# Values of two diagonal steps in one block of matmuls, with a third buffer of probabilities

**Trace summary.** The page is one execution under the profiler, slowest core; times in us unless marked ns, Lnnn a source line. Parts: engine busy times, 40 slices in busy tenths (PEclk is TensorE's granted clock), DMA queues, the critical chain, the costliest instruction groups (busy, mean ns, idle before and its releaser), DMA issues.

```text
span 1359.4 us, 27297 instructions
## 1 busy us (share of the span) xinstructions
PE 1299.2 (96%) x8036; PEld 657.4 (48%) x8036; DVE 1106.9 (81%) x2677; ACT 813.8 (60%) x1761; POOL 226.9 (17%) x314
## 2 busy tenths in 40 slices
PE   6799999999997999989999999999999999999998
PEld 4577777777774333333333333343333333334337
DVE  7979998989887799678878878988878887898603
ACT  2454454444442766766766676676666666666782
POOL 4634344444440000000000000000000000000002
PEclk9999999999998999999999999999999999999999
DMA  6022221211110700710340070070042026000003
GB/s 220 12 56 43 59 59 44 51 36 35 36 36 20 90 2 2 84 14 2 45 54 2 6 95 2 2 94 5 3 64 36 2 28 71 3 2 2 1 1 124
DMA packets 74492, 52.47 MB, mean 39 GB/s; under 512 B 54398, under 2 KB 68502, under 8 KB 74350
## 3 DMA queue, kind: packets, MB, share of 16 engines
q1 hardware_dynamic: 74350, 50.69, 21.7%
HBM read 33.51 MB, written 16.78 MB: 37 GB/s over the span
## 4 chain that ended last, share of the span: by engine, by line
PE 82%; DVE 8%; DMA 4%; issue 3%; ACT 2%; POOL 1%; SPq 0%; DVEq 0%; ACTq 0%; POOLq 0%
PE bank L862 18%; PE bank L814 17%; PE bank L843 15%; PE bank L691 10%; PE bank L723 6%; DMA arena<-neg_rows 4%; PE bank L684 4%; PE bank L925 2%; PE bank L676 2%; DVE chunk_max L1244 2%; PE bank L846 2%; PE bank L717 1%; ACT arena L1075 1%; DVE bank L1249 1%; PE bank L831 1%
## 5 line engine op out<-in xcount | busy, mean ns | idle before, releaser
L1075 ACT ACTIVATE arena<-bank 128x512 f32<-128x512 f32 (+3 forms) x1280 | 590.9, 543 | 269.2 <-PE bank L843 146.7
L1244 DVE TENSOR_REDUCE chunk_max<-bank 128x1 f32<-128x512 f32 x768 | 504.3, 685 | 70.3 <-PE bank L814 64.8
L814 PE MATMUL bank<-arena 99*128 99x512 bf16 (+3 forms) x1212 | 424.7, 355 | 8.8 <-DVE chunk_max L1249 5.7
L843 PE MATMUL bank<-arena 102*128 102x512 bf16 (+3 forms) x1280 | 409.4, 351 | 17.0 <-DMA arena<-neg_rows 10.7
L862 PE MATMUL bank<-arena 128*32 128x512 f32 (+3 forms) x2560 | 303.5, 546 | 1.6 <-ACT o_t L1085 1.5
L814 PEld LDWEIGHTS bank<-arena 99*128 99x128 bf16 x1212 | 115.7, 97 | 330.8 <-DVE chunk_max L1244 161.8
L1249 DVE CUSTOM_DVE_ANT_0 bank<-bank,mask_row 128x128 f32<-128x128 f32 (+3 forms) x512 | 249.5, 496 | 26.4 <-PE bank L814 22.6
L843 PEld LDWEIGHTS bank<-arena 102*128 102x128 bf16 x1280 | 124.9, 98 | 108.6 <-ACT arena L1075 37.5
L547 POOL CAST neg_parts<-neg_max 128x16 bf16<-128x16 f32 x32 | 9.5, 297 | 823.5 <-DVE neg_max L1263 823.5
L846 PE MATMUL bank<-mask_col,ident_b 128*128 128x128 bf16 x512 | 105.1, 221 | 0.0
L723 PE MATMUL bank<-wd_t,arena 128*128 128x256 f32 x384 | 91.2, 385 | 0.9 <-ACT arena L1021 0.9
(11 more groups left out here) (126 smaller groups left out, 1290.9 us busy)
## 6 DMA issues: line engine op xcount, KB each, us to landing
arena<-qk_scratch SPq DMA_DIRECT2D x84, 256.0 KB
qk_scratch<-arena SPq DMA_DIRECT2D x96, 128.0 KB, 2.2
out_dram<-x_all SPq DMA_DIRECT2D x8, 512.0 KB, 2.9
arena<-qk_scratch SPq DMA_DIRECT2D x48, 64.0 KB, 3.0
x_all<-in_L_attn_x_dram SPq DMA_DIRECT2D x1, 2304.0 KB, 14.5
x_all<-in_L_attn_x_dram SPq DMA_DIRECT2D x1, 1536.0 KB, 10.0
arena<-neg_rows SPq DMA_DIRECT2D x96, 4.0 KB
arena<-alibi_dram SPq DMA_DIRECT2D x8, 96.0 KB
```

The lines of the kernel that those rows point to most:

```text
L814: nc.tensor.matmul(ring_ps[slot][:, 0:keys], q_t[i][0:ROWS_MAX, h, t * P:(t + 1) * P], k_t[i][0:ROWS_MAX, h, c * GROUP:c * GROUP + keys], ...
L843: last = nc.tensor.matmul(score_ps[h][:, off:GROUP], k_t[i][0:ROWS_EXP, h, kb * P:(kb + 1) * P], q_t[i][0:ROWS_EXP, h, g * GROUP + off:(g ...
L1075: nc.scalar.activation(probs[step % 2][:, h, off:GROUP], score_ps[h][:, off:GROUP], ACT.Exp).then_inc(exped, 1)
L1244: V.tensor_reduce(dst, scores[:, 0:keys], AX.X, ALU.max).then_inc(taken, 1)
```

**Timings so far.**

- time, median of 3 runs: 1358.78 us (1358.66 to 1358.86)
- the profiled execution: its time, its span: 1361.15 us, 1359.4 us
- TensorE matmul busy: 1299.2 us (96%)
- VectorE busy: 1106.9 us (81%)
- ScalarE busy: 813.8 us (60%)
- chain that ended last: TensorE 82%, VectorE 8%, DMA 4%
- of it values (L862), max matmuls (L814), scores (L843): 18%, 17%, 15%

**Computes.**

```python
s = einsum('bhqd,bhkd->bhqk', q, k) / sqrt(16) + slopes * (i - j) + mask   # mask: -inf above the diagonal
p = softmax(s, axis=-1)
o = einsum('bhqk,bhkd->bhqd', p, v)
```

**Patch.** In the four diagonal steps of a group, TensorE leaves out the value block of the first and of the third, and does it right before that of the second and of the fourth. The probabilities get a third buffer, which lies where the first stage has its gate and up weights; a small search gives every step its buffer.

```diff
+HELD = [i for i, (g, kb) in enumerate(STEPS) if kb >= TPG * g and (kb - TPG * g) % 2 == 0]
+
+def prob_slots():
+    slots = []
+    def free(i, slot):
+        open_steps = [i - 1] + ([i - 2] if i - 2 in HELD else [])
+        if i == NSTEP - 1 and slot == slots[0]:
+            return False
+        if i == NSTEP - 2 and NSTEP - 2 in HELD and slot == slots[0]:
+            return False
+        return all(j < 0 or slots[j] != slot for j in open_steps)
...
+PROB_BUFFERS = 3
+PROB_SLOT = prob_slots()
...
-        wg_t = sb("wg_t", [P, EC, HIDDEN])
-        wu_t = sb("wu_t", [P, EC, HIDDEN])
+        w_gate_up = sb("w_gate_up", [P, 2 * EC * HIDDEN])
+        wg_t, wu_t = (w_gate_up[:, j * EC * HIDDEN:(j + 1) * EC * HIDDEN].rearrange("p (c n) -> p c n", c=EC) for j in range(2))
...
         probs = [take(HPU * GROUP).rearrange("p (h n) -> p h n", h=HPU) for _ in range(2)]
+        probs.append(w_gate_up[:, 0:HPU * GROUP].rearrange("p (h n) -> p h n", h=HPU))
...
                 for h in range(HPU):
-                    last = nc.tensor.matmul(val_ps[h * VW:(h + 1) * VW, off:GROUP], v_u[i][:, kb, h, :], probs[step % 2][:, h, off:GROUP],
+                    last = nc.tensor.matmul(val_ps[h * VW:(h + 1) * VW, off:GROUP], v_u[i][:, kb, h, :], probs[PROB_SLOT[step]][:, h, off:GROUP],
...
                     for h in range(HPU + 1):
-                        if h == HPU:
+                        if h == HPU and step in HELD:
+                            pass
+                        elif h == HPU:
+                            if step - 1 in HELD:
+                                weigh_values(n, i, step - 1)
                             weigh_values(n, i, step)
...
-                    nc.scalar.activation(probs[step % 2][:, h, off:GROUP], score_ps[h][:, off:GROUP], ACT.Exp).then_inc(exped, 1)
+                    nc.scalar.activation(probs[PROB_SLOT[step]][:, h, off:GROUP], score_ps[h][:, off:GROUP], ACT.Exp).then_inc(exped, 1)
```

More of the change, by code:

```diff
@@ L129, in unit_plan, with extend @@
     return out
+HELD = [i for i, (g, kb) in enumerate(STEPS) if kb >= TPG * g and (kb - TPG * g) % 2 == 0]
[8 more added lines that the diff above has]
+        return all(j < 0 or slots[j] != slot for j in open_steps)
+    def extend():
+        if len(slots) == NSTEP:
+            return True
+        for slot in range(PROB_BUFFERS):
+            if free(len(slots), slot):
+                slots.append(slot)
+                if extend():
+                    return True
+                slots.pop()
+        return False
+    assert extend()
+    return slots
+PROB_BUFFERS = 3
+PROB_SLOT = prob_slots()
 def flat(plan):
```

**Outcome.** Change in run time: +0.41%.

| | before | after |
|---|---|---|
| time, median of 11 runs | 1358.86 us (1357.67 to 1363.57) | 1365.70 us (1362.73 to 1368.78) |
| ratio | | 1.0041, 95% interval 1.0028 to 1.0055 |
| the profiled execution: its time, its span | 1361.15 us, 1359.4 us | 1368.26 us, 1366.5 us |
| TensorE matmul busy | 1299.2 us | 1294.6 us |
| VectorE busy | 1106.9 us | 1102.5 us |

The kernel is slower, by 0.41%, though TensorE is busy for 4.6 us less. The attention stage starts at nearly the same place in both traces (its first score matmul 0.3 us later after the change), so what the profiled execution lost came in that stage.

A forecast was written before the change was run, and what follows sets the result against it. The prediction took TensorE to set the attention stage's pace, with 82% of the chain of waits. Second pairs give 7.4 us and first pairs about 3 us, together 10.4 us, so 1348.4 us, between 1342 and 1356.5 us.

The forecast's parts named there:

- 3 us from the pairs made of a group's first and second diagonal step: Attention stage, blocks of 512 and 384 columns merged: about 3 us saved in all, after waits for VectorE.
- 7.4 us from those of the third and fourth: Attention stage, merged value blocks of the third and fourth diagonal steps: 7.4 us saved in all.
- The cost of a block: Value blocks on TensorE: entry and exit together cost 0.23 us a block; 64 fewer blocks save 14.7 us.
- it waits a few tenths of a us on the first pair: First pair of each group: TensorE fills three max-matmul banks faster than VectorE drains them, waiting a few tenths of a us.
- the strongest way to the other side: Three banks fill and starve, 0.5 us per first pair: 16 us lost against 14.7 won, near 1360; slower by over 0.2%: 0.11.
- all other work stays: Whole kernel: only 14.7 us of block switches leave TensorE, nearly all on the path; all other work stays.
- the second pair is short and should give its whole 0.23 us: Third and fourth diagonal steps of each group: each merged pair saves its full 0.23 us, 7.4 us in all.

**Why the prediction was wrong.**

The prediction was 1348.4 us, faster by 10.4 us, with a range of 1342 to 1356.5 us; the kernel took 1365.7 us against 1358.86 us before, slower by 0.41%. The cost that it wanted to save is real, but both terms of its sum failed: 3 us from the pairs made of a group's first and second diagonal step, the first pairs, and 7.4 us from those of the third and fourth, the second pairs.

**The cost of a block was right.** It said that every value block, the value matmuls of one step, costs 0.23 us beyond its columns for entry and exit, which merging saves. With the VectorE reduces cut to half their columns, so that nothing else waits, the first pair of diagonal steps in groups 1 and 3 became 0.24 us shorter by merging. The Trainium skill's page "TensorEngine Tiling (Array Packing)", section Key Properties, says that changing the tiling mode drains TensorE; the value matmuls use 32 columns of the array and all others around them 128, and the measured 0.23 to 0.24 us agree with a drain, though no run here separates it from other costs of the switch.

**The main cause: the first pairs lose instead of giving 3 us, most of it because VectorE does not empty the three banks of the max matmuls, whose results it reduces, fast enough.** The step that failed is "it waits a few tenths of a us on the first pair", sized at about 0.14 us a pair. With only the first and second diagonal steps merged, the kernel took 0.56% (interval 0.34 to 0.77%) more than before, which is 7.6 us. In its trace the attention stage is 8.8 us longer: 5.6 us lie in the first pairs of groups 1 to 3, 2.1 us in those of group 0 and the starts of the units, and 1.0 us at steps 11 to 13, where TensorE waits for transfers. In the six units of the loop the pairs of groups 1, 2 and 3 cost 0.07, 0.14 and 0.20 us each. Against a saving of 0.23 us, the wait is therefore 0.3 to 0.43 us a pair. TensorE sends max matmuls for two steps with no value block between, VectorE needs 685 ns for each 512 columns, and the second of two max matmuls finds no free bank. Making the reduces take 423 ns, in the kernel before and in the one with the first pairs alone, turned the pairs of groups 1 and 3 into gains of 0.24 us, and all the first pairs of groups 1 to 3 from +5.6 us into -1.7 us, each time against the same kernel with separate blocks. That VectorE's pace makes this loss is shown by this; whether a fourth bank would have removed it too was not tried. The whole times say less: with half reduces the first pairs came out 3.3 us below their base by the medians of five executions each, and an estimate from the two intervals allows about -7 to +2 us, which excludes the 7.6 us more of whole reduces but not zero. The prediction had named this wait as the strongest way to the other side, with 0.5 us a pair and 1360 us, and gave it too little weight; the wait came out smaller than that, and the time still passed 1360 us because other things were lost as well.

**A part of the first pairs was not foreseen at all.** It said that all other work stays and took the path to be TensorE's. In group 0 of each unit ScalarE first copies the last group's heads, and its exponentials come late; the value block had filled TensorE's wait for them. Merged, the pair costs 0.20 us in most units, with whole reduces and with half ones. In the last unit, where groups 2 and 3 have no max matmuls to issue, each of their first pairs costs 0.48 us. A value block was filler for latency there, and holding it back took the filler away.

**The second pairs give 0.7 us instead of 7.4.** The step that failed is "the second pair is short and should give its whole 0.23 us". With only the third and fourth diagonal steps merged, the ratio was 0.9995 (0.9984 to 1.0006). The 16 pairs of groups 0 and 2 do nearly what was said: in the traces they give 3.2 us, where 3.7 were forecast. The other 16, in which the values put off are those of steps 10 and 38 of the 40 steps of a unit, 0 to 39, gave this back: with these two put off and nothing else, the kernel was 0.16% slower than before (0.05 to 0.28%), where the blocks alone would have saved 3.7 us. The values of step 10 used to run ahead of TensorE's wait for the rows of negated maxima, which the scores of group 2 need, and now run behind it. Those small transfers are issued about 17 us into a unit and do not land until the bulk of the next unit's loads has drained at about 31 us, so the wait's end does not move with TensorE: in unit 4 its idle time went from 2.16 to 3.22 us, and in sum from 10.7 to 13.9 us. With all pairs but steps 10 and 38, these waits sum to 11.4 us, and with these two alone to 14.3. The bulk itself starts when the last unit's values are done, and with steps 38 and 39 in one block it starts 3.26 instead of 2.83 us into unit 4. How the longer waits divide between step 10 and this later start is open, as the two steps were not held apart.

At the end of the loop body, which holds two units, less queued work covers TensorE's branch once steps 38 and 39 share a block, and the idle time there went from 2.08 to 3.11 us. This happens twice in the kernel; at the five other passages from one unit to the next the same merging makes the steps 3.1 us shorter in sum, against 1.4 us longer at the two branches. So step 38 pays for itself in these traces, and the net loss lies at the wait behind step 10. TensorE's branch took 3.66 and 3.62 us in the trace before and 3.80 and 3.69 us in the one after; the loop's last branch, which is not taken, took 0.08 us in both. The Trainium skill's page "Runtime: NRT & Kernel Launch", section Instruction fetch mechanics, says that a taken branch to a target outside the fetched pages stalls the engine for a fetch; the trace agrees.

**The clock adds to it.** Behind the longer idle time the granted clock was 0.54 and 0.61 over 8 us in unit 4, where it had been 1.00, and four score matmuls took 1.89 instead of 1.03 us. This was left out of the prediction. Steps 11 to 13 of the four waiting units grew by 6.4 us in the profiled execution, their idle time only by 3.2 us, and the merged blocks save about 1 us there, so about 4 us are left for slower matmuls, an estimate from the traces. Over the 10 us around the four waits the mean granted clock was 0.70 to 0.75 in the three traces that put off the values of steps 10 and 38, and 0.83 to 0.87 in the kernel before and the two that put off others only. How much it is on average stays open, as each trace is one execution and the stretches fall differently from run to run.

What stays open besides: why the first pair of group 2 gains only 0.02 us with half reduces (TensorE still waits for VectorE at that place). Whether the third buffer's place costs anything was not tried alone; steps that are not near a merged pair or a wait have the same length to 0.01 us in both traces, so no such cost can be seen.

**What to carry to other kernels.**

Before two bursts on the busiest engine are merged to save a switch, ask for each neighbour what the burst was covering: a ring that another engine drains, a latency, a wait for a transfer, a branch. A ring's depth has to hold for the longest stretch of either kind that the new order makes, in bursts as well as in pauses, and an average says little about that: VectorE, the draining engine, was busy for 93.2 of 110 us in the attention stage, 85%, and still TensorE waited for it in the bursts. Work should lie ahead of a wait whose end does not depend on it, never behind.

**What the runs showed of the hardware that was not expected.**

- A loop's branch on TensorE took 3.6 to 3.8 us when it was taken and 0.08 us when it was not, and 2.0 to 3.1 us of it were exposed. ScalarE went on about 2.5 us after its own branch at the same loop's end, which TensorE's longer one covered.
- Behind 3.22 us of idle time TensorE ran at the lower clock for several us under full work: four score matmuls of 512 columns took 1.89 us instead of 1.03.
- Small transfers issued at 17 us into a unit landed only when the large ones ahead of them had drained, some 14 us later, at about 31 us.
- Halving the columns of VectorE's reduces made a kernel with TensorE 96% busy 1.25% faster: TensorE's busy share hid that it was held back by the ring of banks. Some of this gain is the clock: at three of the four waits for transfers it stayed at 1.00 in that trace, against one of four before.
